# Decay exponents by one stored product, state products as half-precision pairs, and new step orders in a gated delta-rule kernel

## What was changed

- **Decay exponents.** The logs of the decays (clamped at -80) are split into a coarse part on a grid and a fine part; their running sums are made once by TensorE (`rank_sums`), kept as half-precision pairs and stored in DRAM. For each step two transfers bring eight rows of them into partitions 64 to 71 of `moving` and `standing`, whose first 64 partitions hold constant triangle masks. One product of 72 rows for each of the eight systems then gives the exponents. PoolE's `decay_operand` (two operations of 128 x 1024) goes.
- **State products.** `kx` becomes the pair `kx16`, the scaled values the pair `us16`; each float32 product of 256 columns becomes three half-precision ones. ScalarE makes the high halves, VectorE the low half of `kx16` (`cross_low`), PoolE that of `us16` (`scaled_low`).
- **Weights.** ScalarE scales the raw weights in place and then copies the high half, PoolE subtracts for the low half; the tap weights go to ScalarE as well. VectorE's part goes.
- **Moved work.** The unit system goes from VectorE to PoolE (an affine_select). The last level's rows are copied by ScalarE (64 partitions) instead of masked by VectorE.
- **Step orders.** All six levels and the residue of s1 stand in one body; before, the last two levels and the residue came in the next one. The orders of all engines are rewritten.
- **Setup.** The decay logs and their sums are made inside the first step. The level masks are built with fewer, larger operations, the masks for `moving` and `standing` are added on PoolE.

```diff
             def decay_product(h, s):
-                need(pe, "g_le", N(s) * 2 + 2)
-                us_ = slice(4 * h, 4 * h + 4)
-                for part in range(2):
-                    ins = m(bP[h][:], gt16[:], flat(g_le[:, part, us_]), start=(part == 0), stop=(part == 1))
+                n = N(s)
+                need(pe, f"rank_in_{n % 2}", (n // 2 + 1) * 32)
+                K_ = HP + 2 * RANK
+                for u in range(4 * h, 4 * h + 4):
+                    ins = m(bP[h][:, (u % 4) * P:(u % 4) * P + P], standing[0:K_, n % 2, u], moving[0:K_, n % 2, u])
                 ins.then_inc(sig("e_ps"), 1)
...
+            def load_rank(n):
+                need(sp, "e_ps", (n - 1) * 2)
+                hp_, b_ = n // NB, n % NB
+                src = rank_store[8 * hp_:8 * hp_ + 8, b_].rearrange("u k s -> k u s")
+                for side in range(2):
+                    dst = rank_rows(n % 2, side)[side:2 * RANK:2].rearrange("k (u s) -> k u s", s=P)
+                    sp.dma_start(dst, src).then_inc(sig(f"rank_in_{n % 2}"), 16)
...
-            def decay_operand(s):
-                n = N(s)
-                need(pool, "e_ps", n * 2)
...
-                for part in range(2):
-                    gp.tensor_tensor(by_tiles(g_le[:, part]), over_tiles(le16[:]),
-                                     g_cols[:, part, ts, head_cols(s)].unsqueeze(3).broadcast_to([P, TL, PV, P]),
-                                     ALU.mult).then_inc(sig("g_le"), 1)
...
+            def state_pairs(bk, i, s):
+                for g in range(BG):
+                    ins = split_product(bk[:, g * C:g * C + C], [[kx16[:, ring(s), a, g, i] for a in range(2)]],
+                                        [[us16[:, a, g * C:g * C + C] for a in range(2)]])
+                return ins
...
             def key_state(s):
-                need(pe, "us", N(s) * 4 + 4)
+                need(pe, "ush", N(s) + 1)
+                need(pe, "usl", N(s) + 1)
                 need(pe, "kx", N(s) + 1)
-                for g in range(BG):
-                    ins = m(bS[1][:, g * C:g * C + C], kx[:, ring(s), g, 0], us[:, g * C:g * C + C])
-                ins.then_inc(sig("ks_ps"), 1)
+                need(pe, "kxl", N(s) + 1)
+                state_pairs(bS[1], 0, s).then_inc(sig("ks_ps"), 1)
...
+            def weights_high(to, head_, q):
+                qs_ = slice(q * 512, q * 512 + 512)
+                A(w_raw[:, qs_], w_raw[:, qs_], ACT.Copy, scale=W_SCALE).then_inc(sig("w_hi"), 1)
+                act.wait_ge(sig("w_hi"), head_ * 8 + 2 * q + 1)
+                A(w16[:, to, 0, qs_], w_raw[:, qs_], ACT.Copy).then_inc(sig("w_hi"), 1)
...
+            def level_rows_last(s):
...
+                A(yl[HP:P, YL, :, 0:HP], bL[0][HP:P, :].rearrange("p (u s) -> p u s", s=HP), ACT.Copy,
+                  scale=-1.0).then_inc(sig("yt"), 1)
...
+            def scaled_high(s):
...
+                A(us16[:, 0], us, ACT.Copy).then_inc(sig("ush"), 1)
...
+            def scaled_low(s):
+                n = N(s)
+                need(pool, "ush", n + 1)
+                gp.tensor_tensor(us16[:, 1], us, us16[:, 0], ALU.subtract).then_inc(sig("usl"), 1)
...
+            def unit_system(s):
+                n = N(s)
+                need(pool, "at", n + 1)
+                need(pool, "h_ps", (n - 1) * 2)
+                gp.affine_select(out=a1[:, ring(s)], in_=at, compare_op=ALU.not_equal, fill=1.0, base=0,
+                                 pattern=[[0, U], [1, P]], channel_multiplier=-1).then_inc(sig("a1"), 1)
...
+            def cross_low(s):
+                need(dve, "kx", N(s) + 1)
+                V.scalar_tensor_tensor(kx16[:, ring(s), 1].rearrange("p g i s -> p (g i) s"), grid(bB[1]), 1.0 / KQ_SCALE,
+                                       kx16[:, ring(s), 0].rearrange("p g i s -> p (g i) s"), ALU.mult,
+                                       ALU.subtract).then_inc(sig("kxl"), 1)
```

More of the change, by code:

```diff
@@ L37 @@
 GUARD = 0.25
+LOG_LEAST, LOG_GRID, LOG_NONE = -80.0, 49152.0, -60000.0
+RANK = 4
+CONSTS = 22
 W_SCALE = 64.0
@@ L292, in load_weights @@
                 sp.dma_start(w_raw[:], wh[head]).then_inc(sig("w_dma"), 16)
-            for head in range(1, NK):
-                load_weights(head, head)
+            load_weights(1, 1)
+            sp.wait_ge(sig("gate_dma"), 16)
+            sp.wait_ge(sig("beta_rank"), 2)
+            sp.dma_start(rank_store, rank_parts).then_inc(sig("gate_dma"), 16)
+            sp.wait_ge(sig("gate_dma"), 32)
+            sp.wait_ge(sig("pool_const"), CONSTS)
+            def load_rank(n):
[5 more added lines that the diff above has]
+                    sp.dma_start(dst, src).then_inc(sig(f"rank_in_{n % 2}"), 16)
+            load_rank(0)
+            load_rank(1)
+            for n in range(2, STEPS):
+                load_rank(n)
+                if n % NB == 0 and n // NB + 1 < NK:
+                    load_weights(n // NB + 1, n // NB + 1)
             sp.wait_ge(sig("w_lo"), NK * 4)
@@ L380, in layernorm_rstd @@
                 gp.tensor_tensor(rstd[:, ts], ve[:, ts], mhalf[:, 0:TL], ALU.pow).then_inc(sig("ln_rstd"), 1)
-            for b in range(NB):
-                layernorm_rstd(b)
-            gp.memset(e_b[:], 0.0).then_inc(sig("eb_clear"), 1)
+            layernorm_rstd(0)
+            for r in range(2):
+                rank_masks(r)
+            layernorm_rstd(1)
+            pool.wait_ge(cst, CONSTS - 2)
+            for r in range(2):
+                rank_masks_upper(r)
+            layernorm_rstd(2)
@@ L385, in _ @@
+            first_weights_low(0)
+            layernorm_rstd(3)
             gp.tensor_copy(same[:, 0, :], ident16[:]).then_inc(sig("same_ends"), 1)
             gp.tensor_copy(same[:, 7, :], ones[:]).then_inc(sig("same_ends"), 1)
[L387 to L390, removed]
+            first_weights_low(1)
@@ L608, in _, with rank_sums, decay_sums @@
                     ins.then_inc(sig("ba_ps"), 1)
[L610 to L617, removed]
             pe.wait_ge(sig("modT_ready"), 1)
             pe.wait_ge(sig("h_split"), NB)
-            pe.wait_ge(sig("cum_exp"), 1)
-            pe.wait_ge(sig("ba_copied"), 2)
+            pe.wait_ge(sig("hT"), NB * CK * BG)
+            def rank_sums():
+                pe.wait_ge(sig("g_log"), 3 + 2 * NB)
+                pe.wait_ge(sig("pool_const"), CONSTS - 6)
+                pe.wait_ge(sig("ba_done"), 2)
+                for i in range(2):
+                    for b in range(NB):
+                        ins = m(bank[4 + i][:, b * P:b * P + P], sol[:, 1 + i, b * P:b * P + P], le[:])
+                    ins.then_inc(sig("cum_ps"), 1)
+            def decay_sums():
+                pe.wait_ge(sig("same_ready"), 2)
+                gl = glog.rearrange("p t h -> p (t h)")
+                m(bank[3][:], le[:], gl)
+                m(bank[6][:], lt[:], gl)
+                m(bank[7][:], gt[:], gl).then_inc(sig("cum_ps"), 1)
             even_ident = ident16[:].rearrange("p (b h) -> p b h", h=2)[:, :, 0]
@@ L943, in body @@
                     decay_product(0, s0)
+                if s3:
+                    bank_turn_output(1, s0, s3)
+                    turn_output(1, s3)
+                if s1:
+                    level_left(3, s1)
+                    level_right(3, s1)
+                if s3:
+                    bank_output(0, s0)
+                    project_output(0, s3)
+                if s0:
+                    bank_decays(1, s0, s3)
+                    decay_product(1, s0)
                 if s2:
@@ L957, in body @@
                 if s1:
-                    level_left(2, s1)
+                    level_rows(5, s1)
                 if s0:
+                    key_query(s0)
                     key_key(s0)
                 if s1:
[L962 to L967, removed]
+                    level_left(5, s1)
                     bank_z(1, s0, s3)
                     z_rows(1, s1)
-                    level_rows(4, s1)
+                    residue(s1)
+                    level_right(5, s1)
             def turn_hidden(j):
@@ L1115, in _ @@
                 A(h16[:, 0, :, b, :], hT[:, b], ACT.Copy).then_inc(sig("h_high"), 1)
-            act.wait_ge(sig("w_dma"), 16)
-            for q in range(4):
-                A(w16[:, 0, 0, q * 512:q * 512 + 512], w_raw[:, q * 512:q * 512 + 512], ACT.Copy,
-                  scale=W_SCALE).then_inc(sig("w_hi"), 1)
-            act.wait_ge(sig("ba_parts"), 2)
+                if b == 0:
+                    act.wait_ge(sig("w_dma"), 16)
+                weights_high(0, 0, b)
+            tap_weights(0)
+            act.wait_ge(sig("same_ps"), 1)
+            for u in range(U):
+                A(yl[:, :, u], ident16[:].unsqueeze(1).broadcast_to([P, NL, P]), ACT.Copy).then_inc(sig("yl_ready"), 1)
+            act.wait_ge(sig("ba_done"), 5)
             A(ba_exp, ba_neg, ACT.Exp).then_inc(sig("ba_exp"), 1)
@@ L1123, in _, with rank_high, decay_factors @@
             act.wait_ge(sig("ba_exp"), 1)
```

(81 more changed lines are left out.)

452 lines of the change are left out of this document (227 added, 225 removed).

## The program it belongs to

```python
qkv = einsum('btc,dc->btd', x, W_qkv)          # then a causal convolution of 4 taps
decay = exp(-softplus(x @ W_a + dt_bias) * exp(A_log))
q, k = l2norm(q), l2norm(k)
def step(S, inp):
    q_t, k_t, v_t, b_t, d_t = inp
    Sk = einsum('bhi,bhipj->bhpj', k_t, S)
    dv = b_t[..., None] * (v_t - Sk)
    upd = einsum('bhi,bhpj->bhipj', k_t, dv)
    S = S * d_t[:, :, None, :, None] + upd
    return (S, einsum('bhi,bhipj->bhpj', q_t, S))
```

## The kernel as it stood

| | |
|---|---|
| time, median of 3 runs (lowest to highest) | 2099.41 us (2099.03 to 2101.72) |
| profiled execution: time / span | 2098.93 us / 2097.2 us |
| mean granted TensorE clock, share of full speed | 0.98 |
| TensorE matmul busy | 2024.1 us (97%), 23974 instructions |
| VectorE busy | 1870.1 us (89%), 3088 instructions |
| ScalarE busy | 1668.9 us (80%), 3340 instructions |
| PoolE busy | 1402.2 us (67%), 896 instructions |
| chain that ended last | TensorE 93%, VectorE 3%, ScalarE 2% |

### One profiled run, no edit

One profiled execution on the slowest core, in us unless ns is written; L12 is line 12 of the kernel. 1 busy time (PEld: TensorE's weight loads), 2 busy tenths in 40 slices (PEclk: granted clock), 3 DMA queues, 4 the chain that ended last, 5 costly groups with the idle time before them and its releaser, 6 DMA issues.

```text
span 2097.2 us, 61679 instructions
## 1 busy us (share of the span) xinstructions
PE 2024.1 (97%) x23974; PEld 1673.9 (80%) x23974; DVE 1870.1 (89%) x3088; ACT 1668.9 (80%) x3340; POOL 1402.2 (67%) x896
## 2 busy tenths in 40 slices
PE   5599999999999999999999999999999999997999
PEld 3378888888888888888888888888888888886887
DVE  5789999999999999999999999999999999985897
ACT  3488888888888888888888888888888888886332
POOL 3467667777667777667777667777667777663452
PEclk7799999999999999999999999999999999997999
DMA  2000000000000000000000000000000000002100
GB/s 92 21 2 22 2 22 2 22 2 23 2 22 2 2 22 2 22 2 22 2 22 2 22 2 22 2 2 22 2 23 2 22 2 22 2 2 76 41 26 21
DMA packets 12402, 34.06 MB, mean 16 GB/s; under 512 B 1100, under 2 KB 9420, under 8 KB 9684
## 3 DMA queue, kind: packets, MB, share of 16 engines
q1 hardware_dynamic: 12116, 30.11, 4.1%
HBM read 27.99 MB, written 2.11 MB: 14 GB/s over the span
## 4 chain that ended last, share of the span: by engine, by line
PE 93%; DVE 3%; ACT 2%; issue 1%; POOL 1%; DMA 0%; SPq 0%; POOLq 0%; DVEq 0%; ACTq 0%
PE bank L561 83%; PE bank L564 10%; DMA cc<-in_wmod 0%; DVE cc L1596 0%; POOL mask L389 0%; DVE tt L1477 0%; DVE y_acc L1753 0%; DVE yl L1672 0%; ACT sq L1326 0%; ACT sol L1247 0%; DVE w L1572 0%; DVE pt L1646 0%; ACT kn L1175 0%; DVE yl L1503 0%; POOL kx L380 0%
## 5 line engine op out<-in xcount | busy, mean ns | idle before, releaser
L1596 DVE SCALAR_TENSOR_TENSOR cc<-bank,wc,cc 128x510 f32<-128x510 f32 (+2 forms) x768 | 533.9, 736 | 1.1 <-ACT cc L1143 0.8
L561 PE MATMUL bank<-h,w 128*128 128x512 f16 (+1 forms) x1920 | 421.8, 360 | 5.0 <-DVE cc L1596 3.2
L1672 DVE TENSOR_TENSOR yl<-bank,mask 128x512 f16<-128x512 f32 x384 | 263.9, 687 | 53.8 <-PE bank L561 53.8
L437 POOL TENSOR_TENSOR e_b<-ae,b_le 128x1024 f32<-128x1024 f32 x64 | 151.8, 2372 | 214.6 <-ACT ae L1208 214.6
L1224 ACT ACTIVATE inv<-bank 128x512 f16<-128x512 f32 x384 | 231.5, 603 | 74.0 <-PE bank L561 69.0
L561 PEld LDWEIGHTS bank<-h,w 128*128 128x128 f16 x1920 | 172.6, 99 | 144.0 <-issue 4.5
L402 POOL TENSOR_TENSOR g_le<-le,g_cols 128x1024 f16<-128x1024 f16 x128 | 240.8, 1902 | 20.5 <-DVE g_cols L1543 20.5
L1228 ACT ACTIVATE invT<-bank 128x512 f16<-128x512 f32 x384 | 233.1, 607 | 20.8 <-PE bank L561 20.8
L1143 ACT ACTIVATE cc<-bank,wc 128x512 f32<-128x512 f32 x256 | 176.1, 688 | 92.1 <-PE bank L561 92.0
L561 PEld LDWEIGHTS bank<-inv,a 128*128 128x128 f16 x3584 | 187.4, 98 | 58.9 <-ACT inv L1224 17.9
L561 PE MATMUL bank<-inv,a 128*128 128x64 f16 (+1 forms) x3584 | 218.9, 197 | 3.0 <-ACT inv L1224 3.0
(11 more groups left out here) (213 smaller groups left out, 5278.0 us busy)
## 6 DMA issues: line engine op xcount, KB each, us to landing
w_raw<-in_wh SPq DMA_DIRECT2D x16, 1032.0 KB, 4.8
v<-in_x SPq DMA_DIRECT2D x4, 512.0 KB, 4.0
out<-sol SPq DMA_DIRECT2D x16, 128.0 KB, 1.7
w_raw<-in_wgate SPq DMA_DIRECT2D x1, 1024.0 KB, 5.2
cc<-in_wup SPq DMA_DIRECT2D x1, 1024.0 KB, 4.9
pt<-gate_store SPq DMA_DIRECT2D x2, 512.0 KB, 4.5
ae<-in_wdown SPq DMA_DIRECT2D x1, 1024.0 KB, 6.6
sol<-gate_store SPq DMA_DIRECT2D x2, 512.0 KB, 5.9
```

Source lines behind the costliest of these rows:

```text
L437: gp.tensor_tensor(e_b[:, :, 1:P + 1], e_raw, b_le[:], ALU.mult).then_inc(sig("eb"), 1)
L561: return mm(o_, l_, r_, start=start, stop=stop, skip_group_check=True)
L1596: V.scalar_tensor_tensor(dst, src, wc[:, par(s), i, 3 - j:4 - j], dst, ALU.mult, ALU.add).then_inc(sig(f"conv{i}"), 1)
L1672: V.tensor_tensor(lefts(yl[:, l], l), halves(bL[0], l), left(mask[:, l + 1, :], l).unsqueeze(1).broadcast_to([P, U, HP // n_, n_]), ALU.mu ...
```

## Forecast, written ahead of the run

It took TensorE's throughput to bound the steady stretch, with a floor near 27.6 us a step. 2099 less 60 us in the steps and 8 in the setup gave 2031 us, range 1998 to 2078.

## Timing with the edit

Faster: a run takes 3.9% less time than it did.

The changed kernel took 2016.62 us (median of 4 runs, 2016.36 to 2016.89), the kernel before 2099.43 us beside it: 82.8 us less, a ratio of 0.9612 with a 95% interval from 0.9596 to 0.9628. It became faster.

A forecast was written before the change was run, and what follows sets the result against it.

The forecast's parts named there:

- two cheaper TensorE products: TensorE per step: state products 2.28 to 1.47 us, exponents' decay matmuls 1.21 to 0.63-1.01; 1.0 to 1.4 us less.
- The steady step: 64 steps of about 28.8 us, TensorE-bound: 77 us (64 x 1.2) to gain, 60 counted on.
- 895 busy us of 900: Steady stretch: TensorE's matmuls cover 895 of 900 us at full clock, so its throughput bounds the kernel.
- VectorE's relief: VectorE per step loses unit system, last level's mask, weight split and tap weights, gains one low half; no size given.
- ScalarE nearly full: ScalarE per step goes from about 24.8 to 26.6 us, within 1 us of TensorE; part of the gain becomes waits.
- The fear that six levels in one step would outlast it: Strongest way to slower: levels chained through TensorE, VectorE and ScalarE cost 1.7 us more each; slower had chance 0.07.
- The forecast's figure for this way, near 2125 us: End time if the six chained levels outlast the step, costing 1.7 us more each than is saved in waits.
- The setup: Between 45 and 60 us TensorE waited for decay logs, which move into the first step: 8 us gained.
- The step of 28.8 us: Steady step length before the change, from 26 left copies in 125 us at six a step; 64 steps.

The follow-up runs named there:

- the run with 64 rows: Changed kernel with the exponents' product as two matmuls of 512 columns per half step over the 64 mask rows, decays left out: 2060.01 us.
- the run with 128: Changed kernel with the exponents' product as two matmuls of 512 columns per half step, 128 rows, decays left out: 2026.33 us.

## Review

### Why the prediction came out where it did

The forecast was 2031 us, faster; 2016.6 was measured. The direction and the range held, but the account behind the number did not. It put the whole gain of the steps on two cheaper TensorE products. The main cause is another: new step orders, in which TensorE waits less for work of ScalarE and VectorE, together with work taken off VectorE. With both products put back to their former form (the decays left out of the result), the kernel still took 2044.5 us, 55.1 less than the kernel before; the products are the other 27.7 of 82.8. The 55 us hold all the rest of the change. That the order makes most of them is read from the traces, group by group; no run had the new order alone.

**The sizes of the two products.** The forecast took 0.57 us for a float32 state product and 0.37 for its three half-precision matmuls, by the group's busy time over its count: 0.81 us saved a step, and 0.2 to 0.6 for the exponents, 1.2 together. This is the term that was mis-sized. From start to start in one and the same order, the float32 product takes 1.73 / 4 = 0.43 us and the triple 1.31 / 4 = 0.33, so 0.42 a step; the exponents' product fell from 0.87 to 0.45, inside its range. That makes 0.84, and only 0.46 reached the period (27.79 to 27.33), since what TensorE gives up comes back in part as short waits of its next groups: the transposes of the output held 1.08 us against 0.87, as the group behind them waits for VectorE's mask. Put back alone, each product cost 10 us; together they cost 28. Busy time misled twice. It counts the end of a group's last matmul, which overlaps the next group: four float32 matmuls were busy for 1.13 us and held 0.97, and the new half-precision ones come in groups of 6 (105.6 / 768 = 0.138 us each), not of 12 (0.123). And 0.2 of the 1.94 us that the old product held went with its place in the old order.

The triple takes 1.31 / 12 = 0.109 us for a matmul of 256 columns. The Trainium skill, "TensorE: Matmul & The Clock Gate", section "Back-to-back issue gap", has columns over 2.4 GHz plus 2.5 ns for a matmul by itself, which is 0.109 us for 256, and for a stream of weight loads and matmuls about 81 ns at 128 columns and 131 at 512. The stream here agrees with the first and not with the second: the residue's 16 matmuls of 128 columns held 0.89 us, 56 ns each, and six of 512 columns 1.30 us, 216 ns each. The Trainium skill's page "FP8 and Floating Point Precision", section "TensorE Precision Notes", has true float32 as four passes; 0.43 / 0.109 = 4.0 agrees. Three passes for four is thus a quarter saved, not the third and more that the forecast took.

**The steady step.** The forecast had 60 us there and the trace shows 76. Besides the 0.46 us from the products, 0.77 us go out of each step with TensorE's products in their old form (28.56 to 27.79). By the distances between TensorE's groups, 0.65 of it are at places where the old order made TensorE wait, as it started 50 to 58 ns after the end of the instruction that it needed, in every step. Waits for VectorE to free a bank were worth 0.27: of a projection behind the refinement (0.57 to 0.45), and of the exponents behind a left product (1.56 to 1.41). Waits for ScalarE's copies were worth some 0.38: ahead of the residue (the transposes before it, 1.97 to 1.89), at the state products (1.94 to 1.73) and behind the output's transposes (0.96 to 0.87). Of the rest, the float32 group of the first values (`v,tt`) went from 0.97 to 0.89, behind matmuls of 512 columns in place of 64. No such wait was for PoolE, which gave up the exponents' operand in the change; a run that gives it back was not made. The forecast read TensorE as full from 895 busy us of 900 and so saw nothing for an order to gain.

**VectorE's relief.** The forecast named it and gave it no price. It is a condition of the gain: with the unit system and the low half of the weights back on VectorE the changed kernel took 2097.5 us, or 2076.8 with the unit system at a better place. The two together are about 1.9 us of work a step, and 59 us remain lost at the better place; how much of that is load and how much the places tried stays open. The largest piece of the relief is worth nothing by itself: the kernel before, with its unit system moved to PoolE, took 2098.2 against 2100.2 us. So the relief pays in the new order and, as far as it was tried, not in the old one. The old order with all of the relief, and the new products in the old order, were not tried.

**ScalarE nearly full.** The forecast gave it 26.6 us of a step and let 17 of 77 us go for the waits. It has 25.6 (750.27 / 800 of 27.33), 94% of its time, and the waits for it that the distances between TensorE's groups show are small: the levels' rows held 1.50 us a step against 1.41 with both products put back. The fear that six levels in one step would outlast it did not come true: they fit into 27.33 us, with 25.1 us of work on VectorE. With 26.6 us on it (unit system behind the gate), TensorE's weight loads did wait for the levels' masks, inverses and corrections, up to 0.4 us at a time; that kernel took 2076.8 us. The forecast's figure for this way, near 2125 us, does not follow from its words: 1.7 us a step more than is saved would be 2099 + 109 - 8 = 2200. It fits waits of 1.7 us a step with 1.2 saved (32 us more over 64 steps, less 8 of setup: 2123).

**The setup.** The forecast counted 8 us and there were none: the first turn of the keys starts at 83.1 us against 82.4. TensorE began earlier, 7.6 us of work between 45 and 60 us against 0.56. But the logs now stand on VectorE between the first convolutions (from 74.8 to 79.9 us it made the columns of factors that go with them, ahead of the norm of the keys), and TensorE waited 7.5 us for ScalarE's normed keys in that first step, at the lower of its two clock levels (granted 0.50, 1.2 GHz, from 75 to 90 us). The work was moved, not shortened.

**The tail**, which the forecast left out, gave 6.3 us, and 7.2 us with both products put back, so it does not come from them. It fits that the drain no longer holds the last two levels of the last step. Some 2 us of it can be TensorE's clock: the kernel before with only its unit system moved, whose order is the old one, had a tail 2.4 us shorter than the kernel before, with a lowest granted clock of 0.79 over 20 us of it in place of 0.66.

The step of 28.8 us, counted from six copies a step, was close: 28.56.

### What to carry to other kernels

When TensorE shows as full, take the distance from start to start of its groups, and look for groups that hold more than the same group elsewhere: that is where waits and bad neighbours hide. Price a product by such distances, not by busy time over count, and test a saving by putting it back alone and together with its partners, as short waits take part of each. To find a hidden wait, look for starts that come the same few tens of nanoseconds after the end of the same instruction in every step. Where two in-order engines are both over 90% busy, relief of the second one may be worth nothing in one order (2 us here) and much in another (59 us for two pieces).

### What the runs showed of the hardware

A product of 64 rows was dearer than one of 128. Two matmuls of 512 columns held 0.53 us with 64 rows and 0.43 with 128, and the groups on either side held 0.05 to 0.1 us more each; the period was 28.03 against 27.49 us with nothing else changed but the operands (which were other tiles, too). What was lost is the overlap of weight loads with matmuls. Behind one and the same float32 group, the first load began 0.11 us before its own matmul with 128 rows, and together with it with 64. The first two lines are of the run with 64 rows, the last is of the run with 128, where the matmuls start at 1006.61:

```profile
1023.90 0.11 PEld L637 LDWEIGHTS bank<-moving,standing 64*128 64x128 f16 x2
1023.91 0.60 PE L637 MATMUL bank<-moving,standing 64*128 64x512 f16 x2
...
1006.50 0.21 PEld L637 LDWEIGHTS bank<-mask,ident 128*128 128x128 f16 x2
```

The load of the float32 group behind them began 0.53 us after the start of the two matmuls, against 0.22 with 128 rows. Over the whole span the load part of TensorE stood idle for 21.7 us ahead of these loads. The row puts 12.8 of it down to VectorE's `goT`, but that had ended 0.20 us before the load began:

```profile
L637 PEld LDWEIGHTS bank<-moving,standing 64*128 64x128 f16 x256 | 14.1, 94 | 21.7 <-DVE goT L1872 12.8 <-issue 0.8 <-DVE cc L1756 0.4
```

The Trainium skill, "TensorE: Matmul & The Clock Gate", section "LDWEIGHTS (loading the stationary operand)", says that a load of fewer rows takes as long as one of 128. The load's own 94 ns bears that out; what was dearer is the time around it. The products of 72 rows show no such cost in themselves (0.23 us for four of 128 columns, the first load again 0.11 us ahead). The first float32 matmul behind them held 0.16 us in place of 0.11; whether the rows or the short matmuls do that was not tested, nor was why 64 rows cost what they do.

A float32 group of eight 128 x 128 matmuls held 0.89 us behind matmuls of 512 columns and 0.97 behind ones of 64 (`v,tt` after and before, and `sol,tt` in both kernels, behind 64 columns). On PoolE, `affine_select` made the unit system (128 x 1024) in 1.10 us, where a `tensor_tensor` of 128 x 1024 took 1.9 to 2.4 us.
